# First layer of a two-layer network: gate and up with stationary weights, attention and front interleaved behind the expert loop

**Profile.** One profiled execution on the slowest core, in us unless ns is written; L12 is line 12 of the kernel. 1 busy time (PEld: TensorE's weight loads), 2 busy tenths in 40 slices (PEclk: granted clock), 3 DMA queues, 4 the chain that ended last, 5 costly groups with the idle time before them and its releaser, 6 DMA issues.

```text
span 563.7 us, 7946 instructions
## 1 busy us (share of the span) xinstructions
PE 450.4 (80%) x2605; PEld 347.8 (62%) x2605; DVE 425.3 (75%) x707; ACT 244.1 (43%) x495; POOL 374.7 (66%) x240
## 2 busy tenths in 40 slices
PE   3945989997650586999999968988974999987592
PEld 3933767765540363554555527888963999977592
DVE  6592644573239949999999967995989778889964
ACT  2315455555353255666665654501560232330240
POOL 5007435573773017999999995950778999999207
PEclk9967979999895599999999999998987999998987
DMA  7712223411121049992000000000000000000312
GB/s 215 222 39 82 59 55 76 77 35 39 52 58 28 0 195 154 167 267 38 0 0 0 0 0 2 0 12 0 1 1 0 2 1 0 1 0 1 111 39 76
DMA packets 29189, 29.64 MB, mean 53 GB/s; under 512 B 3827, under 2 KB 24819, under 8 KB 28518
## 3 DMA queue, kind: packets, MB, share of 16 engines
q1 hardware_dynamic: 26886, 24.58, 17.8%
q0 software_dynamic: 2272, 4.66, 3.7%
HBM read 20.37 MB, written 8.86 MB: 52 GB/s over the span
## 4 chain that ended last, share of the span: by engine, by line
POOL 37%; DVE 10%; PE 6%; issue 5%; ACT 3%; POOLq 0%; DVEq 0%
POOL l_Z L1029 10%; POOL prod L1068 8%; POOL l_Z L1025 8%; POOL l_q L1075 5%; PE l_acc L1410 4%; DVE prod L1257 1%; DVE l_xs L1281 1%; DVE sc L1263 1%; POOL l_ew L1058 1%; POOL sc L1080 1%; DVE l_ew L1299 1%; DVE xn L1257 1%; PE l_acc L1463 1%; ACT sc L1191 1%; POOL l_ew L1060 1%
## 5 line engine op out<-in xcount | busy, mean ns | idle before, releaser
L314 POOL DMA_INDIRECT l_xg<-l_x_d,l_source x39 | 38.4, 984 | 58.6 <-PE l_lg L446 28.3
L1373 PE MATMUL l_acc<-l_Z,l_xs 128*128 128x512 f32 x128 | 63.2, 616 | 7.6 <-POOL l_Z L1029 6.9
L1025 POOL TENSOR_TENSOR l_Z<-l_Z,l_am 128x1024 f32<-128x1024 f32 x32 | 61.3, 1915 | 5.5 <-DVE g_ffn L1222 5.5
L1068 POOL TENSOR_TENSOR prod<-sc,l_v 128x2048 f32<-128x2048 f32 (+15 forms) x16 | 60.1, 3755 | 5.1 <-ACT sc L1194 3.2
L1029 POOL TENSOR_TENSOR l_Z<-l_Z,l_sr 128x1024 f32<-128x1024 f32 x32 | 61.4, 1919 | 1.5 <-DVE l_sr L1228 1.5
L1441 PE MATMUL l_lg<-xhl,ph 128*128 128x256 f32 (+1 forms) x128 | 48.8, 381 | 0.0
L1121 ACT ACTIVATE l_Z<-l_Z 128x1024 f32<-128x1024 f32 x32 | 33.9, 1060 | 26.5 <-POOL l_Z L1025 26.5
L1361 PE MATMUL l_lg<-ph,l_xth 128*128 128x512 f32 x64 | 43.2, 675 | 1.8 <-DVE g_ffn L1222 1.7
L1114 ACT ACTIVATE l_Z<-l_lg 128x1024 f32<-128x1024 f32 x32 | 32.7, 1023 | 22.4 <-PE l_lg L1364 22.4
L1219 DVE TENSOR_REDUCE l_am<-l_Z 128x32 f32<-128x1024 f32 x32 | 38.0, 1188 | 5.5 <-ACT l_Z L1114 4.7
L1373 PEld LDWEIGHTS l_acc<-l_Z,l_xs 128*128 128x128 f32 x128 | 21.7, 189 | 32.0 <-issue 20.0
(11 more groups left out here) (296 smaller groups left out, 1287.7 us busy)
## 6 DMA issues: line engine op xcount, KB each, us to landing
l_y_d<-l_yo SPq DMA_DIRECT2D x39, 64.0 KB
a_qkv_d<-sc SPq DMA_DIRECT2D x2, 1024.0 KB, 4.8
x_res<-in_x SPq DMA_DIRECT2D x4, 256.0 KB, 3.8
sc<-in_gating SPq DMA_DIRECT2D x1, 1024.0 KB, 8.3
sc<-in_up SPq DMA_DIRECT2D x1, 1024.0 KB, 10.6
l_x_d<-xn SPq DMA_DIRECT2D x4, 256.0 KB, 6.6
prod<-in_phiT SPq DMA_DIRECT2D x1, 1024.0 KB, 4.8
a_qkv_d<-prod SPq DMA_DIRECT2D x1, 1024.0 KB, 8.8
```

The source lines that it names most:

```text
L314: nc.gpsimd.indirect_dma_start(xg[:, j % X_SLOTS, :], None, xd, bass.IndirectOffsetOnAxis(ap=source[:, j:j + 1], axis=0)).then_inc(x_got[j ...
L1025: nc.gpsimd.tensor_tensor(zhalf(v), zhalf(v), over_slots(am, v), ALU.subtract).then_inc(zs, 1)
L1068: nc.gpsimd.tensor_tensor(prod[:, k, :, off:], sc[:, t:t + 1, off:].broadcast_to([P, HD, SEQ - off]), vv[:, :, 0:SEQ - off], ALU.mult).the ...
L1373: last = nc.tensor.matmul(acc_p[:, n, :], xs[:, k, :], Z[:, k, n * BANK:(n + 1) * BANK], start=False, stop=True, skip_group_check=True)
```

**Starting point.**

| what | value |
|---|---|
| time, median of 3 | 563.61 us (562.61 to 564.13) |
| the profiled execution, its time | 565.45 us |
| its span | 563.7 us |
| PE busy | 450.4 us (80%) |
| DVE busy | 425.3 us (75%) |
| POOL (GpSimd) busy | 374.7 us (66%) |
| ACT busy | 244.1 us (43%) |
| mean granted TensorE clock | 0.925 |

**Task.**

```python
xn = layernorm(x)
# s: attention over 256 tokens, 128 wide (queries, keys and values are pairs of numbers)
s = softmax((qr @ kr.T + qi @ ki.T) * scale) @ [vr, vi] -> interleaved @ Wo.T + bo
# f: mixture of 8 experts, 2 chosen for each token
p = softmax(xn @ router); (w1, w2), (e1, e2) = top_k(p, 2); w = softmax([w1, w2])
f = sum over k of w[k] * ((silu(xn @ gating[e_k]) * (xn @ up[e_k])) @ down[e_k])
x = x + s * silu(f)
```

**Change tried.** Gate and up are made with the expert's weights stationary and the turned rows moving, in fp32, so that the product comes out turned already. VectorE copies the expert's weights (128 x 512) to one of two buffers for each tile, with the expert read from the plan. The rounding of weights and rows, and the turn of the product with its copy, are gone; the copy of the result moves from VectorE to ScalarE. In the plan, ScalarE makes the marks, and the sources come before the experts. The attention of groups 1 to 3 comes as whole groups behind the loop, the front of group 0 is put ahead of the attention of group 3, and the front of groups 1 to 3 goes group by group.

```diff
-ATTEND_AT = ((-6, -6, -3, -1, 1, 3),) + tuple(tuple(ROUTED + 4 * g + n for n in (0, 1, 1, 1, 2, 3)) for g in range(3))
-WB_EXP_AT, PREP_AT = 6, 27
+ATTEND_AT = ((-6, -6, -3, -1, 1, 3),)
+WB_EXP_AT, PREP_AT = 18, 7
...
-                STEPS = range(-4, ROUTED + 12)
+                STEPS = range(-4, ROUTED)
...
 PE
                         def gate_up(j):
                             expert[j] = pe.value_load(expert_of[0:1, j:j + 1], min_val=0, max_val=NE - 1)
-                            nc.tensor.matmul(gu(j), xjh[:, j % 2, :], mine(wh), start=True, stop=False)
-                            nc.tensor.matmul(gu(j), xjl[:, j % 2, :], mine(wh), start=False, stop=False)
-                            nc.tensor.matmul(gu(j), xjh[:, j % 2, :], mine(wl), start=False, stop=True).then_inc(gu_ready, 1)
-
-                        def turn_f(j):
+                            pe.wait_ge(wj_ready, j + 1)
+                            pe.wait_ge(xjT_ready, j + 1)
+                            if j >= 2:
+                                pe.wait_ge(fu_ready, j - 1)
+                            for n in range(4):
+                                last = nc.tensor.matmul(gu(j)[:, n * P:(n + 1) * P], wj[:, j % 2, n * P:(n + 1) * P], xT[:, j % 2, :], start=True, stop=True)
+                            last.then_inc(gu_ready, 1)
+
+                        def down(j):
                             pe.wait_ge(fu_ready, j + 1)
-                            for f in range(2):
-                                last = nc.tensor.transpose(fp[:, f, :], fu[:, j % 2, f * P:(f + 1) * P], ident[:, :])
-                            last.then_inc(f_turned, 1)
...
+                        for g in (1, 2):
+                            attend_a(g)
+                            attend_b(g)
+                            attend_c(g)
+                            attend_d(g)
+                        attend_a(3)
+                        attend_b(3)
+                        turn_x1(0)
+                        attend_c(3)
+                        attend_d(3)
                         pe.wait_ge(y_out, ROUTED)
                         pe.wait_ge(o_out, 2 * GROUPS)
-                        turn_x1(0)
-                        turn_x1(1)
                         project(0)
-                        turn_x1(2)
-                        project(1)
-                        turn_x1(3)
-                        project(2)
-                        project(3)
+                        for n in range(1, GROUPS):
+                            turn_x1(n)
+                            project(n)
...
 ACT
-                        round_w(1)
...
+                        act.wait_ge(planned, PLAN_CELLS)
+                        nc.scalar.activation(marks[:, :, 0:ROUTED], in_tile[:, :, :], ACT.Copy, scale=own_place[:, 0:1])
+                        for t in range(NT):
+                            last = nc.scalar.activation(of_tile(marks[:, :, ROUTED:2 * ROUTED], t), of_tile(in_tile, t), ACT.Copy, scale=float(t))
...
+                        attend_act(1)
+                        attend_act(2, (0,))
+                        silu_of(0)
+                        attend_out(3)
+                        take_xh(0)
+                        attend_exp(3)
+                        scale_first(1)
+                        attend_pt(3)
+                        silu_of(1)
...
 DVE
-                        residual_w(0)
...
+                        def copy_w(j):
+                            expert = dve.value_load(expert_of[0:1, j:j + 1], min_val=0, max_val=NE - 1)
+                            if j >= 2:
+                                dve.wait_ge(gu_ready, j - 1)
+                            nc.vector.tensor_copy(wj[:, j % 2, :], wgu[:, bass.ds(expert, 1), :].squeeze(1)).then_inc(wj_ready, 1)
...
                         for s in STEPS:
+                            copy_w(s + 4) if valid(s + 4) else None
                             fuse(s + 2) if valid(s + 2) else None
-                            take_y(s) if valid(s) else None
-                            residual_x(s + 4) if valid(s + 4) else None
...
+                        def add_and_norm(g):
+                            residual(g)
+                            stats1_of(g)
+                            norm1_of(g)
+
+                        attend_max(1)
+                        attend_sum(1)
+                        attend_max(2)
+                        attend_sum(2)
                         mix(0)
+                        add_and_norm(0)
+                        attend_max(3)
+                        take_xl(0)
+                        attend_sum(3)
                         mix(1)
-                        residual(0)
-                        stats1_of(0)
+                        take_kg(0)
+                        add_and_norm(1)
+                        take_xl(1)
                         mix(2)
-                        residual(1)
-                        norm1_of(0)
-                        stats1_of(1)
+                        take_kg(1)
+                        add_and_norm(2)
+                        take_xl(2)
                         mix(3)
...
+                        take_kg(2)
+                        add_and_norm(3)
                         take_xl(3)
-                        take_kg(2)
                         take_kg(3)
```

More of the change, by code:

```diff
@@ L68 @@
 ROOT_GUESS = float(0x5f3759df)
-ATTEND_AT = ((-6, -6, -3, -1, 1, 3),) + tuple(tuple(ROUTED + 4 * g + n for n in (0, 1, 1, 1, 2, 3)) for g in range(3))
-WB_EXP_AT, PREP_AT = 6, 27
-PLAN_CHOSEN, PLAN_MARKS, PLAN_EXPERTS, PLAN_SOURCE, PLAN_POS = range(1, 6)
+ATTEND_AT = ((-6, -6, -3, -1, 1, 3),)
+WB_EXP_AT, PREP_AT = 18, 7
+PLAN_CHOSEN, PLAN_CELLS, PLAN_SOURCE, PLAN_EXPERTS, PLAN_POS = range(1, 6)
 COLS = ["bq0", "bq1", "bk0", "bk1", "bv0", "bv1", "b1q", "b1k", "b1v", "bgate"]
@@ L151, in layer0_block @@
                 wgu, wd = sc[:, 0:HD * 2, :].rearrange("p s n -> p (s n)").rearrange("p (e f) -> p e f", e=NE), r("wd", [P, NE, 2, D])
-                wh, wl = xhl[:, :, :].rearrange("p n (e f) -> p (n e) f", f=2 * FF), r("wl", [P, NE, 2 * FF], F32R)
                 wroute, bo = r("wroute", [P, NE]), r("bo", [P, D])
@@ L163, in layer0_block @@
                 tile_no, tile_start = r("tile_no", [P, ROUTED]), r("tile_start", [P, NT])
-                descending, row_no, own_place = r("descending", [P, NE]), r("row_no", [P, 2 * NT]), r("own_place", [P, 1])
+                descending, own_place = r("descending", [P, NE]), r("own_place", [P, 1])
                 lower = r("lower", [P, NE, NE])
@@ L182, in layer0_block @@
                 xg, yo = r("xg", [P, X_SLOTS, D]), r("yo", [P, Y_SLOTS, D])
-                xjh, xjl = r("xjh", [P, 2, P], F32R), r("xjl", [P, 2, P], F32R)
-                sg, fu, fuT = r("sg", [P, 2, FF]), r("fu", [P, 2, FF]), r("fuT", [P, 2, P])
+                xT, wj = r("xT", [P, 2, P]), r("wj", [P, 2, 2 * FF])
+                sg, fu = r("sg", [P, 2, FF]), r("fu", [P, 2, FF])
                 qs, G, prob, pts = r("qs", [P, 2, SEQ]), r("G", [P, 2, TPB, D]), r("prob", [P, 2, TPB, SEQ]), r("pts", [P, 2, TPB, SEQ])
@@ L200, in layer0_block @@
                 gu = lambda j: mo[:, j % 2, :]
-                xp, fp = mo[:, 2, 0:P], mo[:, 3, 0:2 * P].rearrange("p (f q) -> p f q", f=2)
+                xp = lambda j: mo[:, 2 + j % 2, 0:P]
                 fd = at
@@ L214, in layer0_block @@
                     "consts", "bvb_ready", "var_ready", "rstd_ready", "normed", "turned", "xT_ready", "routed", "folded", "fold_out"))
-                (z_ready, ex_ready, gap_ready, planned, counted, at_place_ready, found_ready, x_stored, wh_ready, wl_ready) = map(sem, (
-                    "z_ready", "ex_ready", "gap_ready", "planned", "counted", "at_place_ready", "found_ready", "x_stored", "wh_ready", "wl_ready"))
+                (z_ready, ex_ready, gap_ready, planned, counted, at_place_ready, found_ready, x_stored) = map(sem, (
+                    "z_ready", "ex_ready", "gap_ready", "planned", "counted", "at_place_ready", "found_ready", "x_stored"))
                 x_got = [sem(f"x_got_{n}") for n in range(X_SLOTS)]
@@ L220, in layer0_block @@
                     "scaled", "silu1", "mixed", "x1_ready", "var1_ready", "rstd1_ready", "normed1", "x1T_ready", "xh_ready", "xl_ready", "qkv_ready", "qv_out", "kg_out"))
[L221 to L224, removed]
+                (x_turned, xjT_ready, wj_ready, gu_ready, sg_ready, fu_ready, y_ready, y_out) = map(sem, (
+                    "x_turned", "xjT_ready", "wj_ready", "gu_ready", "sg_ready", "fu_ready", "y_ready", "y_out"))
+                (qg_ready, q_out, g_out, sc_ready, nb_ready, probs, pt_ready, pt_out, o_ready, o_out, wb_ready, rounded, marked) = map(sem, (
+                    "qg_ready", "q_out", "g_out", "sc_ready", "nb_ready", "probs", "pt_ready", "pt_out", "o_ready", "o_out", "wb_ready", "rounded", "marked"))
                 A_AT, B_AT, MAX_AT, EXP_AT, C_AT, D_AT = ({s: g for g, s in enumerate(steps)} for steps in zip(*ATTEND_AT))
```

(142 more changed lines are left out.)

4 lines of the change are left out of this document (removed).

**After the run.** Slower: a run takes 1.2% more time than it did.

The changed kernel takes 570.37 us (median; 569.89 to 572.64) against 563.87 us for the kernel before in the same comparison: a ratio of 1.0125, 95% interval 1.0092 to 1.0158, so 6.5 us slower. The profiled execution took 570.43 us with a span of 568.7 us, 5.0 us over the 563.7 of before.

| mark | before, us | after, us | after less before |
|---|---|---|---|
| first matmul of gate and up | 47.48 | 42.75 | -4.73 |
| first gather of expert outputs on GpSimd | 135.86 | 122.03 | -13.83 |
| end of the last attention sums | 168.91 | 163.03 | -5.88 |
| first instruction of the second layer on GpSimd | 206.99 | 212.33 | +5.34 |

A forecast was written before the change was run, and what follows sets the result against it. PE was taken to pace the loop, 39 x 1.6 plus about 13 us of stalls. Plan and loop end about 14 us earlier, the tail grows about 16, the second layer is untouched: plus 2, 566 us, range 555 to 577.

The forecast's parts named there:

- the steady loop gains almost nothing: Expert loop: PE paces it at one tile every 1.63 us, and the new tile needs some 1.6 us.
- doubled buffers and the shorter chain absorb stalls: Expert loop: with VectorE relieved too, 39 tiles fall from 84 us to an estimated 75, 9 us less.
- the plan is 4 to 5 us shorter: Plan ahead of the loop: its path loses a weight residual, the marks and the expert computation, some 4 to 5 us.
- The loop as a whole: End of the expert loop: plan and loop savings together should make it come about 14 us earlier.
- the front of group 0 ahead of the attention of group 3: Behind the loop: this order was estimated to end group 3's attention 9 us later relative to the loop.
- a ring of 14 to 15 us a group: Front of groups 1 to 3: projection, copies, residual, statistics, norm, turn and split strictly follow each other, 14 to 15 us.
- The three terms: Front, per group: projection about 4 us, norm and copies 7 us, turn and split 2.6 us.
- The term that was mis-sized: Front: a whole projection takes about 4 us, from half in 1.4 us at best and a granted clock near 0.69.
- the sum for the ring: Front behind attention: groups 1 to 3 in strict sequence take 44 to 45 us instead of 37.
- the tail: Work behind the expert loop, attention and front: forecast to grow by about 16 us.
- The reverse outcome: Loop near its 62 us of PE work, ending 20 us earlier; tail costs 13, giving 557 us; chance of faster 0.37.

**Why the prediction was right, and what it mis-sized.**

The main cause of the slowdown is the new order of work behind the expert loop. It costs about 20 us, against a gain of about 14 in plan and loop: with the changed plan and loop kept and only the old order put back, the kernel took 551.7 us instead of 570.4; with the old plan and loop and only the new order, it took 586.5 instead of 564.7. By the traces some 11 us of it are the front behind attention, where VectorE waits for each group's projection before it goes on to the next, and some 8 a later end of attention.

The prediction was 566 us, slower by 2; it is 570.4, slower by 6.5. The chain of reasons held, and one term was mis-sized. Point by point:

- That the steady loop gains almost nothing, since four fp32 matmuls of 128 columns cost PE about what three fp32r matmuls of 512 and the turn cost: nearly right. Over 19 steady tiles it is 1.61 us each and was 1.72, which makes 2 us; the 1.63 that it read was one of the shorter periods.
- That doubled buffers and the shorter chain absorb stalls, for 9 us: right in size. The loop from first to last matmul went from 85.1 to 76.6 us, and the clock granted in it rose from 0.91 to 0.98. The same small job with two table loads on ScalarE lengthened three tiles by 5.1 us before and by 1.9 now. Which of the buffers, the chain, VectorE's relief and the clock did how much of it, no run separates. That a few copies would cost five times their price beside GpSimd was not foreseen; with GpSimd's constants moved out of the loop the first gather behind it came 2.9 us earlier.
- That the plan is 4 to 5 us shorter: 4.7 us. The loop as a whole was put 14 us earlier, and the first gather behind it came 13.8 earlier.
- That the front of group 0 ahead of the attention of group 3 delays the end of attention by 9 us against the loop: 8.0 us by the traces, 41.0 behind the first gather instead of 33.0. The prediction gave no working for its 9, so the size is partly luck. The scores wait for VectorE to finish that front, a table load and a scaling have come into the path on ScalarE, and the last matmuls of this attention, 3.78 us instead of 2.04, run at a granted clock of 0.50. With the old loop ahead of the new order attention ends 41.9 us behind the first gather, with the new loop ahead of the old order 32.0, so the delay goes with the order; which of its pieces costs how much no run shows.
- That groups 1 to 3 become a ring of 14 to 15 us a group: right as a mechanism, with 15.0 us measured for the first period and 13.8 for the second. The three terms that it named, 4, 7 and 2.6, add up to 13.6 and not to 14 to 15; the 7 and the 2.6 were measured at 6.9 and 2.5. When only the copies of key and gate were put behind the next group's norm, so that VectorE worked during a projection, the first period fell to 10.8 us and the kernel to 564.1 us; in its one traced execution 8 of the 11 us in the front were gone.
- The term that was mis-sized is the projection, and with it the sum for the ring, "44 to 45 us after the attention instead of 37"; it is 49.3, and 38.1 before, counted to the first instruction of the second layer. The projection was put at about 4 us, from the best pace in the front before and the mean clock of 0.69 there. In the ring it takes 5.5 us (177.17 to 182.66), with its matmuls 0.43 us apart: PE runs it after 7 us of idling and a short turn, and the clock granted during it is 0.50. A mean over a stretch with overlapping projections did not tell what one alone would get. The four projections took 4.5, 5.5, 5.3 and 5.2 us, 20.5 where four times 4 were forecast; the other 28.8 us are three times the 9.6 that the prediction's two other terms make. So the tail grew by 19.2 us where 16 were forecast, and that is the difference between plus 2 and plus 5 in the spans.

The reverse outcome that was named, a loop at its bare 62 us and a clock held up in the tail, did not come: the loop took 76.6 us, and the clock granted in the front fell from 0.69 to 0.62.

**What to carry to other kernels.**

When a stage gets faster, look at what stands behind it as a part of its own: here a gain of 14 us in plan and loop and a loss of 19 in a reordering came in one change, and the kernel with the gain alone is 2.3% faster than the one before (1.9 to 2.6). In lists that each engine works through in order, putting the consumer of a matmul directly behind its producer's group closes a ring; write down one period hop by hop and compare it with the busiest engine's own work in it. Staggering the groups by one place, so that this engine has another group's work while a projection runs, gave back 6 to 8 us here. And price a piece at the clock that it will get in its new place: the same projection took 2.8 us behind other work and 5.5 behind idling.

**What the runs showed of the hardware.**

A VectorE copy of 128 x 512 fp32 from SBUF to SBUF takes 0.43 us alone and 2.0 to 2.25 us beside GpSimd's memset and selects on 2,048 columns, each select lasting 2.35 us; with these moved away all 39 copies took 0.41 to 0.64 us. Even an instruction on 128 x 4 numbers went from 0.17 to 2.26 us beside a select, while the batch statistics (0.87 us for four) beside a select and the copies out of PSUM (0.75 us) beside GpSimd's memset and smaller selects did not change: here it counted which instructions met, not how much they moved. The Trainium skill says on its page "SBUF — State Buffer", section "Who interferes with whom", that VectorE in a two-port mode contends with GpSimd for a pair of ports, and that whichever issues first has them for its whole instruction while the other is blocked. A VectorE instruction with two SBUF inputs, it says there, contends with a GpSimd instruction that reads SBUF. The trace agrees: the copy that starts at 107.46, 0.4 us into the first of three selects (from 107.08), ends at 109.71, 0.3 us behind that select's end.

TensorE's next work was dearer behind idling. In the ring the projection came after 7 us without a matmul and a short turn, the granted clock during it was 0.50, the lower level of 1.2 GHz, and its matmuls of 512 columns followed each other every 0.43 us. In the staggered front of the kernel before, where the last three projections follow each other with at most a turn between them, the granted clock at the end (203.5 to 206.3) was 1.00, the level of 2.4 GHz, and six such matmuls took 1.40 us, 0.23 each.
